# Attention steps at which the groups of Q are computed: 5, 7, 9, 11, 13, 15 of a head instead of 3, 5, 7, 11, 13, 15

## The edit

Three numbers in the list of steps change. In TensorE's program and in VectorE's program the first three groups move from steps 3, 5 and 7 to 5, 7 and 9; the last three stay at 11, 13 and 15. Everything else is the same.

```diff
 ST_SUM1 = 2
 ST_SUM0 = 18
 ST_NEGC = 24
-ST_Q = (3, 5, 7, 11, 13, 15)
+ST_Q = (5, 7, 9, 11, 13, 15)
```

## The program it belongs to

```python
x = layernorm(hidden)                               # [8192, 4096]
q_c = x @ Wq_c.T + bq_c                             # [8192, 1536]
q = (q_c @ Wq_up.T + bq_up)                         # 32 heads of 128 + 64
kv = x @ Wkv_c.T + bkv_c                            # 512 + 64 (rope part)
k_nope, v = split(kv[..., :512] @ Wkv_up.T + bkv_up)
scores = einsum('bhqd,bhkd->bhqk', q, k) / sqrt(192)
o = einsum('bhqk,bhkv->bhqv', softmax(scores), v)
out = einsum('bhsv,Hv->bsH', o, Wo) + bo
# then residual, layernorm, x @ W.T + bias + LoRA, residual
```

## Baseline

| | us |
|---|---|
| time before, median of 3 runs | 5572.82 |
| lowest and highest of them | 5226.71 and 5674.56 |
| the profiled execution's own time | 5224.02 |
| its span | 5222.5 |
| PE busy | 5039.4 (96%) |
| DVE busy | 3527.6 (68%) |
| ACT busy | 3178.9 (61%) |
| PE's share of the chain that ended last | 90% |

### Profiler output for the unedited kernel

The page is one execution under the profiler, slowest core; times in us unless marked ns, Lnnn a source line. Parts: engine busy times, 40 slices in busy tenths (PEclk is TensorE's granted clock), DMA queues, the critical chain, the costliest instruction groups (busy, mean ns, idle before and its releaser), DMA issues.

```text
span 5222.5 us, 89400 instructions; the slowest of 8 cores (5217.6 to 5222.5 us)
## 1 busy us (share of the span) xinstructions
PE 5039.4 (96%) x31236; PEld 2201.6 (42%) x31236; DVE 3527.6 (68%) x4030; ACT 3178.9 (61%) x3549; POOL 120.7 (2%) x252
## 2 busy tenths in 40 slices
PE   7999999999999999999999999999999999979998
PEld 3444444444444444444444444444444444324444
DVE  4167876777777777777777777777777777774333
ACT  3046655776767677776767677776767677740000
POOL 0000000000000000000000000000000000000000
PEclk8999999999999999999999999999999999999999
DMA  9367762010010101010010101010110100336663
GB/s 151 66 118 117 116 112 64 16 25 24 18 38 5 38 3 38 16 25 19 23 38 3 40 3 38 16 25 16 25 38 3 38 5 15 85 92 136 134 138 88
DMA packets 74915, 262.74 MB, mean 50 GB/s; under 512 B 8561, under 2 KB 29042, under 8 KB 55666
## 3 DMA queue, kind: packets, MB, share of 16 engines
q0 software_dynamic: 32240, 148.39, 17.8%
q1 hardware_dynamic: 33026, 91.86, 5.5%
q10 hardware_dynamic: 9216, 16.78, 0.8%
HBM read 380.73 MB, written 19.92 MB: 77 GB/s over the span
## 4 chain that ended last, share of the span: by engine, by line
PE 90%; DVE 3%; issue 3%; ACT 3%; DMA 1%; DVEq 0%; POOL 0%; another core or an unknown queue 0%; ACTq 0%; POOLq 0%
PE ps L1106 17%; PE ps L1092 17%; PE ps L1095 10%; PE ps L972 10%; PE ps L1066 8%; PE ps L1204 8%; PE ps L1060 8%; PE ps L1042 5%; PE ps L1029 3%; ACT arena L644 2%; DVE arena L815 1%; PE ps L1078 1%; DMA arena<-xT_til 1%; DVE arena L683 1%; DVE arena L893 0%
## 5 line engine op out<-in xcount | busy, mean ns | idle before, releaser
L644 ACT ACTIVATE arena<-ps,sb_negc_col 128x1024 bf16<-128x1024 f32 x2048 | 2170.4, 1111 | 1000.2 <-PE ps L1096 993.1
L840 DVE TENSOR_TENSOR arena<-arena 128x1024 f32<-128x1024 f32 x960 | 1176.4, 1225 | 101.9 <-DVE arena L838 2.8
L838 DVE TENSOR_TENSOR arena<-arena 128x1024 bf16<-128x1024 bf16 x960 | 663.5, 691 | 815.8 <-ACT arena L644 809.8
L1092 PE MATMUL ps<-arena 128*128 128x512 bf16 x4096 | 1080.8, 378 | 56.0 <-ACT arena L630 36.4
L1106 PE MATMUL ps<-arena 128*128 128x512 bf16 x4096 | 1061.8, 382 | 1.2 <-ACT arena L644 1.2
L1095 PE MATMUL ps<-arena 64*128 64x512 bf16 x2048 | 616.6, 381 | 0.0
L1096 PE MATMUL ps<-arena 64*128 64x512 bf16 x2048 | 616.6, 381 | 0.0
L1106 PEld LDWEIGHTS ps<-arena 128*128 128x128 bf16 x4096 | 316.6, 97 | 677.7 <-issue 435.5
L972 PE MATMUL ps<-arena 128*128 128x512 bf16 (+1 forms) x2560 | 566.5, 384 | 32.6 <-DMA arena<-xT_til 31.3
L1092 PEld LDWEIGHTS ps<-arena 128*128 128x128 bf16 x4096 | 322.3, 97 | 547.6 <-issue 387.2
L1066 PEld LDWEIGHTS ps<-arena 128*128 128x128 bf16 x8192 | 499.2, 98 | 117.3
(11 more groups left out here) (107 smaller groups left out, 2633.0 us busy)
## 6 DMA issues: line engine op xcount, KB each, us to landing
arena<-xT_til POOLq DMA_DIRECT2D x64, 1024.0 KB, 18.4
arena<-qcF_dram SPq DMA_DIRECT2D x32, 1536.0 KB, 6.9
arena<-wffn_til POOLq DMA_DIRECT2D x32, 1024.0 KB, 10.3
arena<-xT_til SPq DMA_DIRECT2D x64, 512.0 KB, 4.8
arena<-wqup_til POOLq DMA_DIRECT2D x16, 1152.0 KB, 9.4
outT_c<-arena ACTq DMA_DIRECT2D x64, 256.0 KB, 2.9
arena<-wqc_til POOLq DMA_DIRECT2D x16, 768.0 KB, 52.0
arena<-wkvc_til POOLq DMA_DIRECT2D x4, 1152.0 KB, 31.9
```

Source lines behind the costliest of these rows:

```text
L644: s.activation(b_P[n % 3][:, half * 1024:half * 1024 + 1024], ps[:, half * 1024:half * 1024 + 1024], AF.Exp, bias=sb_negc_col[:, h % 2:h % ...
L838: v.tensor_tensor(b_Ps, pa, pb, ALU.add).then_inc(p_add, 1)
L840: v.tensor_tensor(b_acc, b_acc, b_Ps, ALU.add).then_inc(acc_add, 1)
L1092: t.matmul(bank(j), kk[:, (4 * i + j) * 128:(4 * i + j) * 128 + 128], qn, start=True, stop=False)
```

## Expected

The prediction took TensorE to bound the kernel in the attention. Its sum was 5224 - 34.5 (wait for the reciprocal gone) + 15 (new wait for the reload), near 5204 us, with a range of 5185 to 5232 us.

## Measured

New time over old: 0.9935, so faster.

The changed kernel takes 5190.93 us as the median of six runs (lowest 5188.93). Against the kernel before, whose lowest of six was 5224.19, the ratio is 0.9935 with a 95% interval of 0.992 to 0.9951: 0.65% faster, some 34 us. The ratio compares only executions in which no die was slowed; the median of before (5437.64 us) contains slowed ones and can't be set beside 5190.93, and the highest of the changed kernel's six (5903.60 us) is a slowed one too. In the profiled executions the span fell from 5222.5 to 5189.7 us.

What follows compares the result with a forecast made beforehand.

Steps and rivals of the forecast that it cites:

- No work is added, so only waits of TensorE can change: In the attention: no matmul, eviction or transfer is added or removed, so only TensorE's waits can change.
- TensorE's steps follow each other without a gap: In the attention: TensorE is the bound, its steps gapless, with VectorE, ScalarE and transfers mostly in their shadow.
- The first wait, 34.5 us, goes in whole: Step 3's group waits 2.28 us for bank 7 until the reciprocal; over 15 odd heads all 34.5 us should go.
- The refill now takes a little longer than the two steps left to it; about 15 us: Fourth group's reload has 6.51 us instead of 13.07 and takes 6.9: about 1 us wait in 15 heads, 15 us.
- The way to the other side: Load before the fourth group takes some 10 us: TensorE waits 3.7 us per head, 56 us against 34.5, giving 5245 us.

## Looking back

### Why the prediction was wrong in part

The main cause of the gain of 33 us is that TensorE no longer stands idle for 2.28 us in each of 15 heads ahead of the first group of Q, where it waited for VectorE's reciprocal. This gap cost more than its idle time, 51.5 us in all: with all groups one step later than before, where neither this gap nor any other wait of the groups is left, the attention took 51.5 us less. The change gave back some 21 us of it (3587.8 against 3567.1 us of attention) by halving the time in which the compressed Q is loaded again.

- "No work is added, so only waits of TensorE can change": the wrong step. It took a wait to cost its idle time. The gap of 2.28 us was also followed by a fall of the granted clock, the share of TensorE's full speed that the chip let it run at: it was 0.61 over such a group, and in 9 of 15 heads the 12 matmuls of the group took about 4.4 us instead of 2.75. That was 15.0 us in the attention, nearly half of what the idle time cost. Six extra matmuls put into the gap, with the wait for VectorE left in place, removed these slow groups and 15.7 us of the attention. The matmuls of the groups were as many as before, but they did not all cost the same. The prediction set this term at nothing.
- "TensorE's steps follow each other without a gap": read wrongly, without harm. By the profile the kernel before also had 31 waits of some 1.1 us in the attention, 35.2 us in all, for ScalarE's copy of a tile of V out of PSUM (L630); the change left them nearly as they were (38.7 us).
- "The first wait, 34.5 us, goes in whole": right. It is not in the changed kernel's waits, and VectorE's backlog behind the reciprocal brought no new wait at step 5.
- "The refill now takes a little longer than the two steps left to it; about 15 us": right in mechanism and size. The 15 refills landed 6.8 to 8.6 us behind their issue, where TensorE was to be ready after some 6.3 us, and TensorE waited 17.3 us in all, 1.15 us on average where 1 was estimated. In one head the wait, 2.12 us, brought a slow group, 1.7 us more. With the last three groups moved two steps earlier and the first three left, so that only the refill got tight, the kernel was slower (ratio 1.0041, 1.0016 to 1.0066).
- The way to the other side, a refill of some 10 us in every head and 5245 us, did not come: the longest refill took 8.6 us.
- The time: 5204 us was forecast, 20 us less than the 5224 of the profile; 5190.93 was measured, 33 us less. It lies in the range of 5185 to 5232, yet the size of the gain was missed, and the missing part is the clock: 34.5 - 15 was set down, 51.5 - 20.7 was the case. The trace of the kernel before had the sign of it: the longest matmul of the groups took 634 ns at a median of 379.

### What to carry to other kernels

Where TensorE is the bound and stands still for 2 us, read also the duration of what it does next: the same group with two durations behind the same gap was here the sign that the clock had fallen (0.61 granted against 1.00), and the gap is worth more than its idle time (here 51.5 us for 34.5). An order of work that serves one wait should be checked against every other distance in the list: moving all six groups by one step kept the time for the refill and took 5171 us, where moving three of them by two took 5191. A bad gap need not be closed to be cheaper: shortening it by 0.6 us, by taking the reciprocal ahead of other work of VectorE, brought 23.9 us in the attention, 15.0 of them from the clock.

### What the runs showed of the hardware that was not expected

Behind idle gaps of TensorE of 2.28 us (2.56 in one head) the granted clock fell in 8 or 9 of 15 cases on every core of the kernel before, with the same work ahead of each gap. With the reciprocal taken first, none of the 14 gaps of 1.69 us was followed by a slow group on any of the eight cores, and the one gap of 1.96 us was on four cores and was not on the other four. In the changed kernel a wait of 2.12 us for the refill was followed by a slow group, one of 2.54 us on the same core was not, nor one of 2.79 us on another. So the length of the gap alone does not tell whether it is hit. With the last three groups moved two steps earlier and the first three left in place, only 1 to 4 of the 15 first groups on a core were slow, behind gaps as long as in the kernel before. What else decides it was not tried here and stays open.
